# Two feed-forwards' weight preparation moved beside the first layer's experts, and a quantised tile loop skewed

## What was changed

`Early` is a new helper of layer 0's experts. It fetches layer 1's and layer 2's weights with the experts' fetches, makes the folding's products on bank Y between the experts' chunks 6 to 17, one group a chunk, has ScalarE copy them out, VectorE sum the absolute weights of layer 2, and GpSimd do the rest of the folding and the rounding. The results go to DRAM and are loaded again by the stages that want them. Layer 1 keeps `gated_ffn` alone. Layer 2 keeps a tile loop alone, which now prepares the activations tile by tile on VectorE and GpSimd, doubles `gate` and `h`, moves the rounding from VectorE and GpSimd to ScalarE, orders the products of tile t + 1 and t + 2 ahead of tile t's transposes, and starts the `Ending` of early tiles in the loop. Core of the diff:

```diff
-def gated_ffn(nc, m, name, chunks, weight, fetch=None, stacked=None, pick=None):
+def gated_ffn(nc, m, name, chunks, weight, fetch=None, stacked=None, pick=None, early=None):
...
                         sp.wait_ge(down_done, 2 * (n - 3) + 2)
                         for dst, source in fetch(n):
                             sp.dma_start(dst, source).then_inc(arrived[n % 3], 16)
+                        if early:
+                            early.moves(sp, n)
                 if ending:
                     ending.fetch(sp)
+                if early:
+                    early.all_stored(sp)
+                if ending:
                     ending.arrive(sp)
...
                 pool.memset(yt[:], 0.0).then_inc(padded, 1)
+                if early:
+                    early.weights(pool)
...
                         second(n - 1, 1)
                     first(n, 1)
                     second(n, 0)
+                    if early:
+                        early.products(pe, n)
...
                             act.activation(a[0:hid, g], h[0:hid, g], ACT.Silu).then_inc(silu_done, 1)
+                    if early:
+                        early.copies(act, n)
...
                         dve.tensor_tensor(hw[0:hid, g], (a if product_first else h)[0:hid, g], C[0:hid, 0:V],
                                           ALU.mult).then_inc(hidden, 1)
+                        if early:
+                            early.sums(dve, n, g)
...
+class Early:
+    F, C8, EPS = 1024, 8, 1e-5
+    FIRST = 6
+    SUMS = 12
...
+        self.parts = [(a, c, g) for a in range(2) for c in range(DC) for g in range(2)]
...
+    def moves(self, sp, n):
+        d, m, F = self.d, self.m, self.F
+        if n == 3:
+            sp.dma_start(self.had[:], d["hadamard"]).then_inc(self.down_arrived, 16)
+            sp.dma_start(self.wd[:], d["L1_ffn_W_down"]).then_inc(self.down_arrived, 16)
+            sp.dma_start(self.su1[:], d["L1_ffn_SU_ug"]).then_inc(self.scales_arrived, 16)
+            sp.dma_start(self.su2[:], d["L1_ffn_SU_dp"]).then_inc(self.scales_arrived, 16)
+            sp.dma_start(self.sc2[:], d["L1_ffn_Wscale_dp"].partition_broadcast(128)).then_inc(self.scales_arrived, 16)
+        if n == 4:
+            sp.dma_start(self.w[:, 0], d["L1_ffn_W_gate"]).then_inc(self.gate_up_arrived, 16)
+        if n == 5:
+            sp.dma_start(self.w[:, 1], d["L1_ffn_W_up"]).then_inc(self.gate_up_arrived, 16)
+        if n == 6:
+            sp.dma_start(self.sc1[:, 0], d["L1_ffn_Wscale_ug"][F:2 * F].partition_broadcast(128)).then_inc(self.scales_arrived, 16)
+            sp.dma_start(self.sc1[:, 1], d["L1_ffn_Wscale_ug"][0:F].partition_broadcast(128)).then_inc(self.scales_arrived, 16)
+        if n in (7, 8, 9):
+            source = d["L2_ffn_" + ("w_gate", "w_up", "w_down")[n - 7]]
+            sp.dma_start(self.q[:, n - 7], source.rearrange("p c f -> p (c f)")).then_inc(self.q_arrived[n - 7], 16)
+        if n == 20:
+            sp.wait_ge(self.down_folded, 1)
+            sp.dma_start(m.down_dram, self.down[:, 1]).then_inc(self.stored, 16)
+        if n == 22:
+            sp.wait_ge(self.gate_up_folded, 8)
+        if n in (22, 24):
+            sp.dma_start(m.gu_dram[:, n // 2 - 11], self.gu[:, n // 2 - 11]).then_inc(self.stored, 16)
+        if n in (33, 34, 35):
+            sp.wait_ge(self.rounded, n - 32)
+            sp.dma_start(m.wq_dram[n - 33], self.wq[:, n - 33]).then_inc(self.stored, 16)
+    def all_stored(self, sp):
+        sp.wait_ge(self.stored, 16 * 6)
+    def products(self, pe, n):
+        k = n - self.FIRST
+        if 0 <= k < 12:
+            if k == 0:
+                pe.wait_ge(self.down_arrived, 32)
+            if k == 4:
+                pe.wait_ge(self.gate_up_arrived, 32)
+            if k > 0:
+                pe.wait_ge(self.kept, k)
+            if k < 4:
+                last = pe.matmul(self.bank[:], self.had[:, 0, :],
+                                 self.wd[:, 2 * k:2 * k + 2, :].rearrange("p a n -> p (a n)"), start=True, stop=True)
+            else:
+                a, c, g = self.parts[k - 4]
+                for c2 in range(DC):
+                    last = pe.matmul(self.bank[:], self.had[:, 1 if c and c2 else 0, :],
+                                     self.w[:, a, c2, g * 512:(g + 1) * 512], start=(c2 == 0), stop=(c2 == DC - 1))
+            last.then_inc(self.product, 1)
+        if n == 19:
+            pe.wait_ge(self.kept, 12)
+            pe.wait_ge(self.ones_ready, 1)
+            pe.wait_ge(self.summed, 12)
+            pe.matmul(self.bank[:, 0:12], self.ones[:], self.part[:].rearrange("p k q -> p (k q)"), start=True,
+                      stop=True).then_inc(self.totalled, 1)
+    def copies(self, act, n):
+        k = n - self.FIRST - 1
+        if 0 <= k < 12:
+            act.wait_ge(self.product, k + 1)
+            if k < 4:
+                act.activation(self.down[:, 0, 2 * k:2 * k + 2, :].rearrange("p a n -> p (a n)"), self.bank[:], ACT.Copy,
+                               scale=1.0 / 32).then_inc(self.kept, 1)
+            else:
+                a, c, g = self.parts[k - 4]
+                act.wait_ge(self.su_ready, 1)
+                act.activation(self.gu[:, c, a, g * 512:(g + 1) * 512], self.bank[:], ACT.Identity,
+                               scale=self.su1[:, c:c + 1]).then_inc(self.kept, 1)
+    def sums(self, dve, n, g):
+        i = 2 * (n - self.SUMS) + g
+        if 0 <= i < 12:
+            k, q = i // 4, i % 4
+            dve.wait_ge(self.q_arrived[k], 16)
+            dve.tensor_reduce(self.part[:, k, q:q + 1], self.q[:, k, q * 512:(q + 1) * 512], AX.X, ALU.add,
+                              apply_absolute_value=True).then_inc(self.summed, 1)
+        if n == 20 and g == 1:
+            link = chain(dve, self.dve_steps)
+            dve.wait_ge(self.totalled, 1)
+            link(dve.tensor_reduce(self.total[:], self.bank[:, 0:12].rearrange("p (k q) -> p k q", k=3), AX.X, ALU.add))
+            link(dve.tensor_scalar(self.m.wscale[:], self.total[:], 1.0 / (D * self.F), self.EPS, ALU.mult, ALU.add))
+            dve.reciprocal(self.wr[:], self.m.wscale[:]).then_inc(self.scale_ready, 1)
+    def weights(self, pool):
+        link = chain(pool, self.steps)
+        pool.memset(self.ones[:], 1.0).then_inc(self.ones_ready, 1)
+        pool.wait_ge(self.scales_arrived, 16 * 5)
+        pool.tensor_scalar(self.su1[:], self.su1[:], 1.0 / 16, None, ALU.mult).then_inc(self.su_ready, 1)
+        pool.wait_ge(self.kept, 4)
+        for r in range(3):
+            h = 1 << r
+            src = self.down[:, r % 2].rearrange("p (b two h) n -> p b two (h n)", two=2, h=h)
+            dst = self.down[:, 1 - r % 2].rearrange("p (b two h) n -> p b two (h n)", two=2, h=h)
+            link(pool.tensor_tensor(dst[:, :, 0], src[:, :, 0], src[:, :, 1], ALU.add))
+            link(pool.tensor_tensor(dst[:, :, 1], src[:, :, 0], src[:, :, 1], ALU.subtract))
+        down = self.down[:, 1]
+        link(pool.tensor_tensor(down, down, self.su2[:].unsqueeze(2).to_broadcast([128, self.C8, D]), ALU.mult))
+        pool.tensor_tensor(down, down, self.sc2[:].unsqueeze(1).to_broadcast([128, self.C8, D]),
+                           ALU.mult).then_inc(self.down_folded, 1)
+        for n, (a, c, g) in enumerate(self.parts):
+            pool.wait_ge(self.kept, 5 + n)
+            piece = self.gu[:, c, a, g * 512:(g + 1) * 512]
+            pool.tensor_tensor(piece, piece, self.sc1[:, a, g * 512:(g + 1) * 512],
+                               ALU.mult).then_inc(self.gate_up_folded, 1)
+        pool.wait_ge(self.scale_ready, 1)
+        for k in range(3):
+            q = self.q[:, k]
+            link(pool.tensor_scalar(q, q, self.wr[:, k:k + 1], -1.0, ALU.mult, ALU.max))
+            link(pool.tensor_scalar(q, q, 1.0, MAGIC, ALU.min, ALU.add))
+            pool.tensor_scalar(self.wq[:, k], q, MAGIC, None, ALU.subtract).then_inc(self.rounded, 1)
...
+        early = Early(nc, st, m, d)
         gated_ffn(nc, m, "l0f_", [(128, (n // 16, n % 16), False) for n in range(32)] + [(128, None, False)] * 4,
-                  weight, fetch, stacked, pick)
+                  weight, fetch, stacked, pick, early)
...
+        down = st.sb("l1f_down", [128, C8, D])
+        yield Head("l1f_ln", loads=[(gu[:], m.gu_dram), (down[:], m.down_dram)])
...
+    with Stage(nc) as st:
+        wq = [st.sb(f"l2f_wq{k}", [128, 2048], BF16) for k in range(3)]
+        yield Head("l2f_ln", turn=False, loads=[(wq[k][:], m.wq_dram[k]) for k in range(3)])
+        quantised_tiles(nc, st, m, wq, m.wscale)
+def quantised_tiles(nc, st, m, wq, wscale):
...
+        @block.tensor
+        def _(pe):
+            def turn_x(t):
+                pe.wait_ge(xb_ready, t + 1)
+                if t >= 2:
+                    pe.wait_ge(x_kept, t - 1)
+                ps = spare[t % 2][:].bitcast(BF16)
+                for c in range(DC):
```

(248 more changed lines are left out.)

175 lines of the change are left out of this document (removed).

## The program it belongs to

```python
# layer 1: Walsh-Hadamard transforms of the activations around a gated feed-forward (256 -> 1024 -> 256)
x = fwht(x * SU_ug)
gate, up = (x @ W_gate.T) * Wscale_ug[F:], (x @ W_up.T) * Wscale_ug[:F]
y = (fwht(silu(gate) * up * SU_dp) @ W_down.T) * Wscale_dp
# layer 2: activations rounded to 8 bits, weights to -1, 0, 1
wq(w) = clip(round(w / s), -1, 1) * s,          s = mean(|w|) + 1e-5
xq(x) = clip(round(x / s), -128, 127) * s,      s = max(max(|x|, last axis), 1e-5) / 127
y = xq(h) @ wq(w_down).T,  h = sigmoid(xq(x) @ wq(w_gate).T) * (xq(x) @ wq(w_up).T)
```

## Where the time went without the edit

| what | us |
|---|---|
| time, median of 3 (lowest, highest) | 3655.61 (3653.19, 3659.32) |
| profiled execution: its time / its span | 3656.49 / 3654.6 |
| TensorE busy over the span | 3292.0 (90%) |
| GpSimd busy over the span | 459.6 (13%) |
| quantised loop, one operation: up times gate, VectorE (128x1024) | 1.28 |
| maximum of a row, VectorE (128x1024) | 1.22 |
| clip, VectorE (128x1024) | 0.69 |
| to bf16, GpSimd (128x1024) | 2.77 |
| eight transposes, TensorE | 1.03 |
| eviction of the transposes, ScalarE | 1.01 |
| eight down products, TensorE | 1.89 |
| addition to x, VectorE (128x256) | 0.48 |
| moments of two tiles, VectorE (0.75 + 0.30 + 0.17) | 1.22 |

### One profiled run, no edit

One profiled execution on the slowest core, in us unless ns is written; L12 is line 12 of the kernel. 1 busy time (PEld: TensorE's weight loads), 2 busy tenths in 40 slices (PEclk: granted clock), 3 DMA queues, 4 the chain that ended last, 5 costly groups with the idle time before them and its releaser, 6 DMA issues. The chain is left out here.

```text
span 3654.6 us, 57087 instructions
## 1 busy us (share of the span) xinstructions
PE 3292.0 (90%) x22597; PEld 2128.6 (58%) x22597; DVE 1740.0 (48%) x3604; ACT 1359.7 (37%) x2337; POOL 459.6 (13%) x311
## 2 busy tenths in 40 slices
PE   4899999987999799999998889989999996458898
PEld 3567777764555343777776467744777775234444
DVE  5535555533222544666663243445666665455222
ACT  3335556621111322666662122222666662113221
POOL 4312211200000325000000000034000000103000
PEclk8889999988999899999999999999999998578899
DMA  1131222210111020111111010021122210000011
GB/s 28 35 100 51 56 61 59 53 29 26 39 44 43 1 83 27 38 49 49 49 44 52 10 45 23 29 72 27 39 49 49 49 45 38 13 10 21 26 39 34
DMA packets 182970, 149.54 MB, mean 41 GB/s; under 512 B 77604, under 2 KB 155414, under 8 KB 181408
## 3 DMA queue, kind: packets, MB, share of 16 engines
q1 hardware_dynamic: 182704, 145.88, 14.9%
HBM read 110.44 MB, written 13.37 MB: 34 GB/s over the span
## 5 line engine op out<-in xcount | busy, mean ns | idle before, releaser
L1720 ACT ACTIVATE l1x_shared<-l1x_shared,l1x_a_low 128x1500 f32<-128x1500 f32 x112 | 173.1, 1545 | 188.7 <-DVE l1x_shared L1676 186.5
L1720 ACT ACTIVATE l2x_shared<-l2x_shared,l2x_a_low 128x1500 f32<-128x1500 f32 x112 | 173.1, 1546 | 188.5 <-DVE l2x_shared L1676 188.5
L1720 ACT ACTIVATE l0x_shared<-l0x_shared,l0x_a_low 128x1500 f32<-128x1500 f32 x112 | 173.3, 1547 | 187.6 <-DVE l0x_shared L1676 180.8
L1611 PE MATMUL l0x_a_T_ps<-ident,l0x_shared 128*125 128x128 f32 x1344 | 176.1, 281 | 15.5 <-issue 14.7
L1611 PEld LDWEIGHTS l0x_a_T_ps<-ident,l0x_shared 128*125 128x125 f32 x1344 | 155.2, 187 | 39.6 <-issue 37.9
L1611 PE MATMUL l2x_a_T_ps<-ident,l2x_shared 128*125 128x128 f32 x1344 | 176.5, 281 | 0.8 <-ACT l2x_shared L1720 0.8
L1611 PE MATMUL l1x_a_T_ps<-ident,l1x_shared 128*125 128x128 f32 x1344 | 176.5, 281 | 0.8 <-ACT l1x_shared L1720 0.8
L1595 PE MATMUL l1x_a_S_ps<-l1x_kt,l1x_a_q 64*128 64x375 f32 x896 | 172.2, 501 | 0.5 <-DVE l1x_shared L1676 0.5
L1595 PE MATMUL l0x_a_S_ps<-l0x_kt,l0x_a_q 64*128 64x375 f32 x896 | 172.1, 501 | 0.5 <-DVE l0x_shared L1676 0.5
L1595 PE MATMUL l2x_a_S_ps<-l2x_kt,l2x_a_q 64*128 64x375 f32 x896 | 172.0, 501 | 0.6 <-DVE l2x_shared L1676 0.6
L1611 PEld LDWEIGHTS l1x_a_T_ps<-ident,l1x_shared 128*125 128x125 f32 x1344 | 155.2, 187 | 29.8 <-issue 28.2
(11 more groups left out here) (655 smaller groups left out, 6109.0 us busy)
## 6 DMA issues: line engine op xcount, KB each, us to landing
l0f_gu<-in_L_ffn_gu SPq DMA_DIRECT2D x36, 256.0 KB, 2.5
l0x_a_q<-l0x_qa SPq DMA_DIRECT2D x64, 96.0 KB, 2.8
l1x_a_q<-l1x_qa SPq DMA_DIRECT2D x64, 96.0 KB, 2.2
l2a_w<-in_L_attn_qkv SPq DMA_DIRECT2D x16, 384.0 KB, 3.0
l2x_a_q<-l2x_qa SPq DMA_DIRECT2D x64, 96.0 KB, 2.3
l0x_raw<-in_ctx SPq DMA_DIRECT2D x16, 375.0 KB
kv_rotated<-l0x_v SPq DMA_DIRECT2D x16, 375.0 KB
kt_rotated<-l0x_kt SPq DMA_DIRECT2D x16, 375.0 KB, 4.4
```

The lines of the kernel that those rows point to most:

```text
L1611: last = pe.transpose(T_ps[0:KP, g, kk * 128:(kk + 1) * 128], p[:, n % 2, j % HJ // 3 * 2 + j // HJ, j % 3 * KP:(j % 3 + 1) * KP], m.ident[:])
L1720: act.activation(p[:, n % 2], p[:, n % 2], ACT.Exp, bias=low[:, n % 2, 1:2], scale=-1.0, accum_out=den[:, b % 2, k:k + 1]).then_inc(exp_re ...
```

## Timing with the edit

The edit saved 2.5% of the run time.

The changed kernel takes 3561.83 us (median of 4 runs, 3559.16 to 3562.83). The kernel before, run beside it, takes 3654.4 us. The ratio is 0.9745, with a 95% interval from 0.9728 to 0.9762: 92.6 us or 2.5% faster. The profiled execution has a span of 3561.0 us. TensorE is busy 3273.7 us of it (92%), GpSimd 550.4 us (15%).

A forecast was written before the change was run, and what follows sets the result against it. TensorE was taken to bound the first layer's experts, a chain across engines the folding and quantised feed-forward: 3655.6 - 32.8 - 69 + 17.4 = 3571 us. Predicted: 3570 us, 8 times in 10 between 3552 and 3592.

The forecast's parts named there:

- TensorE sets the time in the experts, so the 40 moved passes cost 17.4 us: First layer's experts: TensorE busy 313.2 of 320 us, so 40 folding passes added to its queue cost about 17.4 us.
- Copies, sums and GpSimd's passes fit into idle time: First layer's experts: ScalarE busy 40 and VectorE 88 of 320 us, GpSimd not at all, so this moved work fits.
- The folding is worth 32.8 us, all on the path: Folding, first product to first gate product: removing it saves 32.8 us, because nothing else runs there.
- TensorE mostly waits there: Folding: a chain across engines was said to set the time, with TensorE mostly waiting; no separate size given.
- The quantised stage falls from 147 to 78 us, about 7 us a tile: Quantised feed-forward: 16 us to first clip, 50 for seven more tiles, 12 behind; 78 instead of 147 us, 69 saved.
- The chain from clip to clip: Quantised loop: ScalarE pass 1.1, transposes 1.0, eviction 1.0, down product 1.9, addition 0.5, moments 0.6, clip 0.7; about 7 us.
- its two TensorE terms: Quantised loop, within each tile's period: transposes at 1.0 us and the down product at 1.9 us.
- a rise of the clock: Quantised loop: if TensorE's clock rises in the denser loop, some 6 us more are gained; not in the sum.
- Filling and tail: Quantised feed-forward: 16 us to the first clip and 12 us behind the last tile.
- Slower if SyncE's queue waited for GpSimd: Experts: SyncE waiting for GpSimd delays fetches, starving TensorE; must cost over 84 us, giving about 3670; chance of slower 0.02.

## Looking back

### Why the prediction was right, and which of its terms was mis-sized

The forecast was 3570 us, some 85 us less than before; measured were 3561.8 us, 92.6 less. The outcome is three gains and one price: 53 us from the new tile loop with its activations (that part alone took the quantised stage from 147.2 to 94.3 us), another 24 us from layer 2's weight sums and rounding (94.3 to 69.9 us), 32.5 us from layer 1's folding, less 17.8 us that the folding's products cost beside the experts. (With the weights prepared early and the old loop kept, that stage took 126.6 us, so counted in that order the weights are worth 21 and the loop 57 us.) The main cause is the loop's order: with VectorE made to add a tile's down product, and take its moments, in the same tile again, and all else of the change kept, the kernel took 3602.9 us instead of 3561.8, the loop went back from 5.95 to 11.89 us a tile (12.68 before the change), and VectorE's eight additions waited 44.7 us for down products instead of 8.3 (55.8 before the change).

Point by point, with the prediction's step first:

- *TensorE sets the time in the experts, so the 40 moved passes cost 17.4 us.* Measured 17.5 us up to the end of the experts' products, 17.8 up to the next layer's first query product. It rested on 32 passes in 13.90 us at the place they came from, and on TensorE being busy 313 of 320 us at the place they went to. The 7 us free in those 320 lay behind the experts' products; among them TensorE was busy without a gap, so the step stood on firmer ground than it was given.
- *Copies, sums and GpSimd's passes fit into idle time.* They did. TensorE met no new wait among the experts' products, although GpSimd became busy for 91 of 320 us.
- *The folding is worth 32.8 us, all on the path.* Measured 32.5 us, from the last eviction ahead of it to the first gate product behind it. The prediction's remark that TensorE mostly waits there was wrong, without a consequence for the sum: its products ran for 19.2 of the 32.8 us.
- *The quantised stage falls from 147 to 78 us, about 7 us a tile.* The direction and the path held; the size was off by 8 us, nearly all of what the total was off by. This was the mis-sized term: it fell to 69.9 us, at 5.95 us a tile over the first six periods. The chain from clip to clip (pass to bf16, transposes, eviction, down product, addition, half the moments, clip) was the right one, but its two TensorE terms were taken at the lower clock of the old loop, 1.03 and 1.89 us. In most tiles of the new loop they take 0.62 and 1.05 us, 1.25 us less a tile. Where the clock was low again, in the last period, they took 1.03 and 1.89 us; that period was 7.11 us, some 0.6 of it a table load on ScalarE ahead of the pass to bf16. The prediction named a rise of the clock as a possible extra of some 6 us and left it out of the likeliest case; it came. No errors cancelled: the other terms were within half a microsecond. Filling and tail, 16 and 12 us in the prediction, are 15.0 us to the end of the first clip and 12.2 us behind the last one.
- *Slower if SyncE's queue waited for GpSimd.* It never did: SyncE's waits in the experts were for the experts' own down products, and the last rounding ended at 1124.1 us, 40 us before the first store of the rounded weights at 1164.1.

The clock is a consequence here and not a second cause beside the order. The granted clock of the loop was 0.63 before, 0.95 after, and 0.53 with the addition put back. With TensorE's waits filled by products of no use, the addition still in its own tile, it was 0.97 (on another chip), and the stage took 100.4 us instead of 110.3. So of the 40.4 us of the stage that the order is worth, some 10 come by way of the clock. Of this behaviour the Trainium skill says, in TensorE: Matmul & The Clock Gate, Part 1, that "the default state is throttled, and activity releases the throttle"; the rise from 0.53 to 0.97 with nothing but products added agrees with it.

What bounds the loop now is no longer one tile's chain alone. VectorE is busy 29.9 of 35 us and ScalarE 27.4 (before, 32.7 and 12.2 of 76 us). At the full clock VectorE's own passes and the chain through the down product arrive together: between the first two clips (3085.40 and 3090.70 us) the down product ends at 3090.23, VectorE comes to the addition at 3090.30, and it has had no idle time of note since 3086.40. So a faster TensorE should gain little there; that was argued from these rows and not tried. In the later tiles, where the clock fell, VectorE did wait for the down product, 8.3 us in all.

The stages behind the quantised one have the same instructions in all kernels. Their time up to the last feed-forward was 169.8 us before and 167.2 after; it was 166.5 with only the new loop, 166.8 with only the early weights and 167.9 us with the addition put back. TensorE's busy time there follows it (128.9, 126.4, 125.7, 126.1 and 127.1 us) at a granted clock of 0.81 before and 0.82 or 0.83 in the others. What moves that clock was not tried; no part of the explanation rests on it.

### What to carry to other kernels

When a loop hands each tile through all engines and back to the first, look at the idle time ahead of the last step of a tile on the engine that also makes the first step of the next. If the two stand in program order, the loop can be serial whatever is prefetched elsewhere, as here with all the double buffers in place; moving that last step behind the next tile's first steps was worth 41 us. Price TensorE at the clock that the new schedule will earn: the eight down products of a tile took 1.89 us in the loop that waited and 1.05 in most tiles of the one that did not. Weight work that depends on no activation can be put beside a stage whose bound is another engine: its price is what it adds to that engine's queue, here 17.5 us for 40 passes; the work of the other engines lengthened nothing that the trace shows.

### What the runs showed that was not expected

GpSimd is much slower on some passes over one tensor than the other engines, and slower, per column, than on its own passes over two tensors. The groups of GpSimd in the experts of the changed kernel (line, operation, tiles and shapes, count, busy us, mean ns):

```profile
L2349 POOL TENSOR_SCALAR e_q<-e_q,e_wr 128x2048 f32<-128x2048 f32 x3 | 21.5, 7167 | 20.0 <-DVE e_wr L2323 20.0
...
L2351 POOL TENSOR_SCALAR e_wq<-e_q 128x2048 bf16<-128x2048 f32 x3 | 16.1, 5374 | 0.2
...
L2336 POOL TENSOR_TENSOR e_down<-e_down 128x1024 f32<-128x1024 f32 x3 | 7.1, 2351 | 0.2
```

A pass of two operations over 2048 columns takes 7.17 us, where VectorE's passes over the same weights took 1.23 to 1.29 us before. The pass to bf16 takes 5.37 us against VectorE's 1.23. Subtractions of two tensors of 1024 columns take 2.35 us against VectorE's 1.22, a factor of 1.9. The Trainium skill's GPSIMD Engine Reference, section 4.1, puts GpSimd at about half of VectorE's speed for two inputs, which agrees, and at roughly line rate for one input, which these rows contradict; the measurement decides. It cost nothing here, since the three roundings had from 1064 to 1164 us and needed 60.

The stores and their way back were cheap as well. This is the tile view of the rounded weights on their way to DRAM:

```profile
L2268 SPq DMA_DIRECT2D ternary<-e_wq x3: 430/430/431, 1164.1 to 1182.3; - x3
...
DMA to landing us min/median/max: 3.5/4.2/4.5
```

512 KB each landed within 4.5 us, and their loads for layer 2, issued some 35 us ahead of its stage, within 5.7 us. The experts' own weights kept arriving in time: TensorE waited for none.
